# Layer 2 and the tower of a DLRM/CIN kernel, behind its last tile

### Which function is being tuned?

```python
def _cin_layer(X0, Xi, W, b):
    Wr = W.reshape(H, F0_, Fi)
    return jnp.einsum('hjk,bjd,bkd->bhd', Wr, X0, Xi) + b[None, :, None]
...
for W, b in Ws:                       # three layers, 39 -> 128 -> 128 -> 128
    Xi = _cin_layer(X0, Xi, W, b)
    res.append(Xi.sum(axis=2))
...
h = jnp.concatenate([z, dense_ctx], axis=1)
h = jnp.maximum(h @ W_top1 + b_top1, 0.0)     # 400 -> 512
h = jnp.maximum(h @ W_top2 + b_top2, 0.0)     # 512 -> 256
y = h @ W_top3                                # 256 -> 1
```

### Which lines change?

Layer 2 of the last tile is divided by columns: the samples of groups 0 to 13 (112 columns) are multiplied between the last group's chunks, in two parts, and the samples of groups 14 and 15 (16 columns) behind the last G copy. The tower's first layer writes four banks, one for each block of 128 outputs, and is worked term by term over all blocks instead of block by block. Its dense and first terms stand before and behind the last G product. Each block has a ReLU of its own with a semaphore count of its own, and the second and third layers go by these counts.

```diff
--- before.py
+++ after.py
@@ -171,6 +171,8 @@
         misc = pb("misc")
 
 
+        last_h1_banks = [y_act[0], y_act[1], cin0_bank, y_dve[2]]
+        last_h2_banks = [g_ps, y_dve[0]]
         one_banks = [misc, g_ps, y_act[0], y_act[1]]
         two_banks = [y_dve[2], y_dve[0]]
         first_banks = [y_dve[2], y_dve[0], y_dve[1], misc, g_ps, y_act[0]]
@@ -220,6 +222,9 @@
         s_h1 = sem("h1_made")
         s_h2p = sem("h2_summed")
         s_h2 = sem("h2_made")
+        s_last_h1p = sem("last_h1_summed")
+        s_last_h1 = sem("last_h1_made")
+        s_last_h2p = sem("last_h2_summed")
         s_yp = sem("y_summed")
         s_y = sem("y_made")
         s_out = sem("y_stored")
@@ -456,6 +461,20 @@
                 for m in range(N2 // P):
                     ins = nc.scalar.activation(h2[:, m, :], misc[:, m * P:(m + 1) * P], ACT.Relu, bias=bt2_sb[:, m:m + 1])
                 ins.then_inc(s_h2, 1)
+
+            def last_relu1(t):
+                wait(act, s_h2p, t, 1, 0)
+                for m in range(N1 // P):
+                    act.wait_ge(s_last_h1p, m + 1)
+                    nc.scalar.activation(h1[:, m, :], last_h1_banks[m][:, 0:P], ACT.Relu,
+                                         bias=bt1_sb[:, m:m + 1]).then_inc(s_last_h1, 1)
+
+            def last_relu2(t):
+                wait(act, s_yp, t, 1, 0)
+                for m in range(N2 // P):
+                    act.wait_ge(s_last_h2p, m + 1)
+                    nc.scalar.activation(h2[:, m, :], last_h2_banks[m][:, 0:P], ACT.Relu,
+                                         bias=bt2_sb[:, m:m + 1]).then_inc(s_h2, 1)
 
             def y_copy(t):
                 wait(act, s_yp, t, 1, 1)
@@ -510,8 +529,8 @@
             g_copy(TILES - 1, GPT - 1)
             res1_copy(TILES - 1)
             res2_copy(TILES - 1)
-            relu1(TILES - 1)
-            relu2(TILES - 1)
+            last_relu1(TILES - 1)
+            last_relu2(TILES - 1)
             y_copy(TILES - 1)
 
 
@@ -731,16 +750,65 @@
                 nc.tensor.matmul(g_ps[:, 0:GB * FJ], x2[:, i % 2, :], x_diag[:, q % 2, i % QG, :, :],
                                  start=True, stop=True).then_inc(s_g, 1)
 
-            def layer2(t, js, last=False):
+            def layer2(t, js):
                 for j in js:
                     if j == 0:
                         wait(pe, s_gc, t, GPT, GPT)
 
                         wait(pe, s_y, t, 1, 0)
-                        wait(pe, s_xbd, t, 2, 2 if last else 3)
+                        wait(pe, s_xbd, t, 2, 3)
                     ins = nc.tensor.matmul(misc[:, 0:P], w2[:, j, :], g_sb[:, j, :], start=(j == 0), stop=(j == F - 1))
                     if j == F - 1:
                         ins.then_inc(s_cin2, 1)
+
+            def last_layer2(t, js, g0, g1):
+                cols = slice(GB * g0, GB * g1)
+                for j in js:
+                    if j == 0:
+                        wait(pe, s_gc, t, GPT, g1)
+
+                        wait(pe, s_y, t, 1, 0)
+                        wait(pe, s_xbd, t, 2, 2)
+                    ins = nc.tensor.matmul(misc[:, cols], w2[:, j, :], g_sb[:, j, cols], start=(j == 0), stop=(j == F - 1))
+                    if j == F - 1 and g1 == GPT:
+                        ins.then_inc(s_cin2, 1)
+
+            def last_top1(t, ms, k):
+                for m in ms:
+                    cols, to = slice(m * P, (m + 1) * P), last_h1_banks[m][:, 0:P]
+                    if k == 0:
+                        if m == 0:
+                            wait(pe, s_dense, t, 16, 16)
+                            wait(pe, s_ztop0, t, 1, 1)
+                            wait(pe, s_scaled, t, GPT * AC, GPT * AC)
+                            wait(pe, s_res0, t, PPT, PPT)
+                        if m == N1 // P - 1:
+                            wait(pe, s_steps, t, GPT * STEPS, GPT * STEPS)
+                        nc.tensor.matmul(to, wt1_dense[:, cols], dense, start=True, stop=False)
+                    if k == 1 and m == 0:
+                        wait(pe, s_ztop1, t, 1, 1)
+                    if k == 2 and m == 0:
+                        wait(pe, s_ztop2, t, 1, 1)
+                    ins = nc.tensor.matmul(to, wt1_z[:, k, cols], z_top[:, k, :], start=False, stop=(k == 2))
+                    if k == 2:
+                        ins.then_inc(s_last_h1p, 1)
+
+            def last_top2(t):
+                wait(pe, s_gc, t, GPT, GPT)
+                for k in range(N1 // P):
+                    pe.wait_ge(s_last_h1, k + 1)
+                    for m in range(N2 // P):
+                        ins = nc.tensor.matmul(last_h2_banks[m][:, 0:P], wt2_sb[:, k, m * P:(m + 1) * P], h1[:, k, :],
+                                               start=(k == 0), stop=(k == N1 // P - 1))
+                        if k == N1 // P - 1:
+                            ins.then_inc(s_last_h2p, 1)
+
+            def last_top3(t):
+                for k in range(N2 // P):
+                    wait(pe, s_h2, t, 1, k + 1)
+                    ins = nc.tensor.matmul(misc[0:1, 0:P], wt3_sb[:, k:k + 1], h2[:, k, :],
+                                           start=(k == 0), stop=(k == N2 // P - 1))
+                ins.then_inc(s_yp, 1)
 
             def top1(t, m):
                 if m == 0:
@@ -833,17 +901,23 @@
             pe.wait_ge(s_w2, 16)
             pe.wait_ge(s_top, 16 * 6)
             tiles(pe, body)
-            for m in range(DC):
-                dve_chunk(TILES - 1, GPT - 1, m)
-                if m == 1:
-                    g_matmul(TILES - 1, GPT - 2)
-            g_matmul(TILES - 1, GPT - 1)
-            layer2(TILES - 1, range(F), last=True)
-            for m in range(N1 // P):
-                top1(TILES - 1, m)
-            for m in range(N2 // P):
-                top2(TILES - 1, m)
-            top3(TILES - 1)
+            t, early = TILES - 1, N1 // P - 1
+            dve_chunk(t, GPT - 1, 0)
+            dve_chunk(t, GPT - 1, 1)
+            last_layer2(t, range(16), 0, GPT - 2)
+            g_matmul(t, GPT - 2)
+            dve_chunk(t, GPT - 1, 2)
+            last_layer2(t, range(16, F), 0, GPT - 2)
+            dve_chunk(t, GPT - 1, 3)
+            dve_chunk(t, GPT - 1, 4)
+            last_top1(t, range(early), 0)
+            g_matmul(t, GPT - 1)
+            last_top1(t, range(early, N1 // P), 0)
+            last_layer2(t, range(F), GPT - 2, GPT)
+            last_top1(t, range(N1 // P), 1)
+            last_top1(t, range(N1 // P), 2)
+            last_top2(t)
+            last_top3(t)
 
 
 def kernel(**inputs):
```

### Where does the old version spend its time?

The page is one execution under the profiler, slowest core; times in us unless marked ns, Lnnn a source line. Parts: engine busy times, 40 slices in busy tenths (PEclk is TensorE's granted clock), DMA queues, the critical chain, the costliest instruction groups (busy, mean ns, idle before and its releaser), DMA issues.

```text
span 1424.2 us, 26645 instructions
## 1 busy us (share of the span) xinstructions
PE 1314.9 (92%) x6200; PEld 1071.8 (75%) x6200; DVE 1095.7 (77%) x2978; ACT 844.2 (59%) x2833; POOL 1019.1 (72%) x852
## 2 busy tenths in 40 slices
PE   0359999999999999999989999999999999999997
PEld 0247787887878777887778878787778887788876
DVE  2129999689876989678886899769886788958982
ACT  1136676466655666566664666556665666656771
POOL 7689698668975598666986689755986669745660
PEclk9989999999999999999999999999999999999998
DMA  6121311013111121112210031111211122100000
GB/s 219 24 74 45 67 47 46 20 29 71 47 48 43 25 71 43 30 43 48 67 48 22 27 71 47 48 43 24 72 44 28 43 51 65 45 25 22 4 1 0
DMA packets 100438, 65.41 MB, mean 46 GB/s; under 512 B 70854, under 2 KB 77134, under 8 KB 99590
## 3 DMA queue, kind: packets, MB, share of 16 engines
q1 hardware_dynamic: 89513, 60.70, 16.1%
q0 software_dynamic: 10752, 2.77, 2.2%
HBM read 14.04 MB, written 2.24 MB: 11 GB/s over the span
## 4 chain that ended last, share of the span: by engine, by line
PE 75%; POOL 8%; issue 5%; DVE 5%; SPq 2%; DMA 2%; ACT 1%; DVEq 0%; POOLq 0%; ACTq 0%
PE y_act L707 26%; PE y_dve L707 24%; PE cin L698 12%; POOL emb L353 6%; PE misc L741 5%; PE g_ps L731 4%; DVE parts L583 3%; POOL parts L368 2%; DMA ids_tile<-in_ids 2%; SPq L292 2%; PE misc L752 2%; ACT scaled L430 1%; PE misc L762 1%; PE misc L754 1%; PE misc L677 1%
## 5 line engine op out<-in xcount | busy, mean ns | idle before, releaser
L430 ACT ACTIVATE scaled<-y_act,x_bd 128x128 f32<-128x128 f32 x2560 | 720.1, 373 | 477.5 <-PE y_act L707 435.2
L583 DVE SCALAR_TENSOR_TENSOR parts<-y_dve,x_bd,parts 128x128 f32<-128x128 f32 x2432 | 669.4, 341 | 226.5 <-PE y_dve L707 209.4
L368 POOL TENSOR_TENSOR parts<-parts,scaled 128x512 f32<-128x512 f32 x384 | 505.8, 1317 | 138.9 <-ACT scaled L430 126.7
L353 POOL DMA_INDIRECT emb<-in_tbl,ids_tile x336 | 348.4, 1037 | 72.7 <-issue 39.0
L707 PE MATMUL y_act<-w_hi,x_hi 128*128 128x512 f32 x640 | 326.8, 511 | 26.9 <-ACT scaled L430 13.8
L707 PE MATMUL y_dve<-w_hi,x_hi 128*128 128x512 f32 (+1 forms) x640 | 288.8, 451 | 13.2 <-DVE parts L583 12.8
L368 POOL TENSOR_TENSOR parts<-scaled 128x512 f32<-128x512 f32 x128 | 164.6, 1286 | 158.3 <-ACT scaled L430 117.0
L698 PE MATMUL cin<-z,w 117*128 117x256 f32 (+1 forms) x896 | 265.7, 378 | 0.4 <-DVE z L547 0.4
L707 PE MATMUL y_act<-w_lo,x_hi 128*128 128x512 f32 x640 | 255.2, 399 | 0.0
L707 PE MATMUL y_act<-w_hi,x_lo 128*128 128x512 f32 x640 | 254.7, 398 | 0.0
L707 PE MATMUL y_dve<-w_lo,x_hi 128*128 128x512 f32 (+1 forms) x640 | 247.5, 387 | 0.0
(11 more groups left out here) (63 smaller groups left out, 693.4 us busy)
## 6 DMA issues: line engine op xcount, KB each, us to landing
x_lay<-x_f SPq DMA_DIRECT2D x558, 78.0 KB
emb<-in_tbl,ids_tile POOLq DMA_INDIRECT x336
x_diag<-x_bd SPq DMA_DIRECT2D x256, 9.8 KB
g_sb<-in_w_t SPq DMA_DIRECT2D x1, 2496.0 KB, 14.0
w<-in_w_t SPq DMA_DIRECT2D x1, 2496.0 KB, 19.9
turned<-emb SPq DMA_DIRECT2D x7, 312.0 KB, 5.3
x_f<-turned SPq DMA_DIRECT2D x7, 312.0 KB
x_f<-turned SPq DMA_DIRECT2D x7, 128.0 KB
```

Of the source, the lines that this page charges most:

```text
L353: nc.gpsimd.indirect_dma_start(out=emb[:, f * D:(f + 1) * D], out_offset=None, in_=tables[f], in_offset=bass.IndirectOffsetOnAxis(ap=ids_t ...
L368: nc.gpsimd.tensor_tensor(out_, a, b, ALU.add).then_inc(s_pool, 1)
L430: ins = nc.scalar.activation(to[:, k * H:(k + 1) * H], y_act[(AC * i + m) % ACT_BANKS][:, k * H:(k + 1) * H], ACT.Copy, scale=x_bd[:, i, j ...
L583: nc.vector.scalar_tensor_tensor(out=acc, in0=bank[:, k * H:(k + 1) * H], scalar=x_bd[:, i, j:j + 1], in1=acc, op0=ALU.mult, op1=ALU.add). ...
```

### How fast was the old version?

| | |
|---|---|
| median of 3 runs | 1426.35 us |
| the profiled execution: its time | 1426.04 us |
| its span in the trace | 1424.2 us |
| TensorE busy (matmul) | 1314.9 us, 92% |
| VectorE busy | 1095.7 us, 77% |
| mean granted TensorE clock | 0.986 |
| the last group's first VectorE chunk starts on TensorE | 1388.93 us |
| the last group's last chunk starts its last pass | 1393.55 us |
| layer 2 behind the last tile starts, takes | 1398.91 us, 11.67 us |
| the last G copy (ScalarE L419) | 0.70 us |

### What was predicted before the run?

One chain bounds the last 37 us: VectorE's steps to x2, G product, copy, layer 2, tower. Layer 2 about even, tower up to 7.5 us saved, some 4 lost to the clock: 4.8 saved, 1421.5 us, range 1418.3 to 1424.3.

### Did it help?

The kernel needs nearly the same time, 0.45% more.

The changed kernel took 1431.86 us (median of 7 runs, 1430.52 to 1436.09), the kernel before 1426.32 us in its 7 runs beside it: a ratio of 1.0045, 95% interval 1.0031 to 1.0059. It is slower by about 6.4 us, and 7.6 us above the upper end of the forecast range.

The account below looks back on a forecast made before the run.

Parts of the forecast that it names:

- the price of a 16-column matmul: Rest of layer 2 on the chain: 78 matmuls, 0.066 us apart, cost 5.2 us, ending at 1410.2 against 1410.6 before.
- The clock: TensorE still idles about 2 us before x2, which lowers the granted clock: some 4 us lost, 3.5 to 5 saved.
- The delay of `x2`: Last group's chunks: 32 matmuls hold back the third, 46 more the fourth and fifth; x2 at 1403.4, 6.3 us later.
- The tower: From layer 2's end to y's sum: 11.8 us before, then 4.7 us at full clock or 7.5 at half.
- The other side: Strongest way to slower: 16-column matmuls cost like 128-column ones at half clock; rest 16 us, kernel 1432 us; slower 0.07.

### Why was the prediction wrong?

Forecast were 1421.5 us, between 1418.3 and 1424.3; measured were 1431.86 us.

**The main cause.** The change makes TensorE work layer 2 of the last tile twice: 78 matmuls over 112 columns and 78 over 16, where before there were 78 over 128, and each costs what one over 128 columns costs at the same clock. On top of that, the clock fell to 1.2 GHz 1.3 us into the 16-column matmuls and did not come back while they ran. So the 78 left on the chain took 15.65 us in the traced execution. With the same 78 made to stream all 128 columns they took 8.93 us, the clock stayed at 2.4 GHz, and over all runs the kernel's ratio to the kernel before went from 1.0045 to 1.0001. The low clock is thus 6.7 us of these 15.65, about the whole measured loss of 6.4 us. Without it the change would have moved nothing, since the tower's gain and the split's extra matmuls cancel: with the tower's part alone the kernel ran at a ratio of 0.995, and with split and tower at full clock at 1.0001. With the split alone, under the old tower, it ran at 1.0117.

**The step that failed: the price of a 16-column matmul.** The prediction took 0.066 us, from transposes of 39 columns, and so 5.2 us for the 78 that stay on the chain. They took 15.65 us, 10.45 us more, and the forecast as a whole was off by 10.4. The step was wrong twice, in the price and in the clock at which it is paid. At full clock the 78 would need some 8.8 us, not 5.2: the starts of 16-column, 112-column and 128-column matmuls are all 0.112 us apart there, and 0.213 us at half clock (16 and 128 columns). Above 128 columns the price does go with the columns: the last G product, two FP32 matmuls of 320 columns, took 0.54 us at full clock, 0.27 each, 2.4 times 0.112 for 2.5 times the columns. So this work stops getting cheaper near 128 columns. The transposes have stationary operands of 39 rows and are recorded as one instruction each, and they are no measure for a product with 128 rows of weights, which is recorded as two. What sets the 0.112 us was not isolated. The Trainium skill, "TensorE: Matmul & The Clock Gate", section "LDWEIGHTS (loading the stationary operand)", says that the time of a weight load goes with the columns of the stationary operand and not with its rows, about P / 1.2 ns for P columns. An estimate from it is 107 ns for 128 columns. The 0.112 us at full clock is near that; the 0.213 us at half clock is not, nor are the transposes, with 128 such columns and 0.066 us. The same page of the Trainium skill, in its section "Terms", calls `transpose_mode` 4x faster for FP32. That may be why the transposes are cheaper; no run here tested it.

**The clock.** The prediction expected the clock to fall from TensorE's idle time before `x2`, and to cost some 4 us. The idle time was not there: the early terms of the tower filled it, but for 0.25 us. The clock fell nevertheless, at 1410.7, and it stayed at half for 17.1 us (before: 6.8 us, 1397.7 to 1404.6). That cost 6.7 us in the rest of layer 2 and 1.2 us in the tower, against the run with the rest over 128 columns. With the 112-column part moved behind the chunks, the clock fell after 19.7 us in which TensorE had no gap, the last 4.4 of them spent on 16-column matmuls. The Trainium skill, "TensorE: Matmul & The Clock Gate", section "Why this matters for your kernels", advises against idle gaps between bursts of matmuls to keep the clock up. The kernel before agrees (the clock fell behind 3.3 us of idle time); here it fell without any, and the measurement decides. That 16 columns in place of 128 made the difference is shown by the run that changed nothing else; why such matmuls keep the clock low is not. Nor are they the only ones: with the split alone, the clock stayed at half through 9.2 us of the old tower's first layer, without a gap and with 128 columns, in which pairs of matmuls with 16 rows of weights stand between those with 128.

**The delay of `x2`.** Forecast were 6.3 us, measured 7.4. The 112-column matmuls took 0.111 us each and not 0.1, so the two parts took 8.7 us and not 7.8; the 0.1 had come from dividing a window by its count, and a window also counts matmuls that began ahead of it. The mechanism was right: the fourth chunk stood behind 46 matmuls. But the delay is not what decides: with these matmuls moved behind all chunks, `x2` was no longer late, TensorE was, and the kernel took as long (ratio 1.0053).

**The tower.** Forecast were 4.7 us at full clock and 7.5 at half, against 11.8 before (the last 4.2 of them at half clock). Measured were 5.9 us in the changed kernel, which began it at 0.50 and ended it at 1.00, and 4.7 us with the tower's part alone. This step was right, and that part alone makes the kernel 0.5% faster (ratio 0.9933 to 0.9966).

**The other side.** The prediction did name what happened: a 16-column matmul at the price of a 128-column one at half clock, 16 us for the rest, 1432 us. It gave slower as a whole 7 in 100. The trace of before had layer 2's own matmuls 0.11 us apart at full clock and 0.21 at half, and no row of such weights with few columns, so nothing showed that fewer columns would be cheaper.

### What carries over to other kernels?

Dividing a chain of FP32 products in two by the streamed columns doubles the number of weight loads and matmuls. With weights of 128 x 128, pieces of 112 and of 16 columns cost as much as one of 128: count instructions, and divide only where the extra ones fit into idle time of TensorE as a whole (no run here had such room). Watch the granted clock of narrow work: if it sinks to 1.2 GHz, streaming more columns than are needed can be faster (8.93 us in place of 15.65 here). And where a tail is a chain of small layers, working them term by term in banks of their own, with one ReLU and one count for each block, pays (11.8 us became 4.7).

### What did the runs show of the hardware?

- The granted clock fell, and stayed low, while the records show TensorE busy without a gap: in the changed kernel 17.1 us at 0.50, the first 14.4 of them over matmuls of 16 columns. With 128 columns in the same place it stayed at 1.00.
- FP32 matmuls with 128 x 128 weights start 0.112 us apart at a clock of 1.00 whether they stream 16, 112 or 128 columns; with 320 columns they took 0.27 us. At 0.50, 16 and 128 columns both take 0.213 us.
- The early terms of the tower did not hold the clock either: with the tower's part alone it fell at 1398.6, behind 2.6 us of matmuls whose weights alternate between 16 and 128 rows and 0.8 us of idle time.
- Matmuls in this alternation are dear. At a clock of 1.00 a pair of dense-term matmuls (16 rows of weights) took 0.41 us and the pair of 128-row ones behind it 0.42, while pairs of 128-row ones among themselves took 0.22 us. By these rows some 0.2 us go with each change of the rows; no run changed the rows alone. The order of the changed kernel changes them eight times.
